# A vision block on one core: the score pass of attention in result tiles of 64 and 34 rows, a smaller selected square, the value products first, and loads moved at two stage borders

## The chip, the core and the metric

The kernel runs on one core of a Trainium2 chip. A core has TensorE (PE, matrix products, with its weight loads shown apart as PEld), VectorE (DVE), ScalarE (ACT), GpSimd (POOL) and SyncE (SP, which issues most of the DMAs). The metric is the device time of one execution in microseconds (us); lower is better. Ahead of the change it is 3210.34 us, the median of three runs.

## What is computed

64 images of 196 patch tokens and 256 channels pass through a patch embedding, one block of attention with relative positions, and a feed-forward block with a shared network and eight experts of which each token uses two.

```python
h = tok(x, W, b)                       # 64 x 196 x 256
h = h + attn(layernorm(h), ...)        # 16 heads of 16
h = h + ffn(layernorm(h), ...)         # shared network + top 2 of 8 experts

# attn, per head:
term1 = Q @ K.T                        # 196 x 196
term2 = Q @ r.T ; term4 = v @ r.T
scores = (term1 + u @ K.T + rel_shift(term2 + term4)) / sqrt(dk)
out = softmax(scores) @ V
```

`rel_shift` moves row q of the position term by an amount that depends on q, so that an element of the shifted table belongs to row q on and below the diagonal and to row q + 1 above it. In between lies one column (key q + 1) that has no position term.

## The kernel before

The program is a chain of stages with a barrier between them: `project` (embedding, norm, Q, K, V), `attend`, `route` (norm and gate), `shared_network` and `expert_networks`. Semaphores order the engines inside a stage; each engine has its own instruction list, written by hand.

**`attend`.** The work is cut in 256 slots: 64 images (index k) of four quads of heads (q). A slot has two positions, c = 0 and c = 1, for the two halves of 98 (`TILE`) query rows. Two images form a pair (index n) whose stacked operands `L`, `U` and `K` (query stack for the lower side, query stack of the next row for the upper side, key stack; 96 rows deep) are loaded by SP. There are two passes over the scores:

- The first pass (`stage_s`, six slots ahead, `LAG = 6`) finds the maximum of each query row. For each head it puts the lower alternative in `psS` and the upper alternative of the 98x98 diagonal square in `psD`. In c = 0 the columns right of the square come from `U` directly, by two products per head (L1013, L1014); in c = 1 one product of 196 columns does (L1016). A product of 4 columns (L1003) writes the column that has no key. DVE then copies `psD` over `psS` where the mask `later` says so (L930), and takes the maximum (L936). PE may write `psD` and the two banks of `psS` again only when DVE is done with them (signals `chosen` and `s_max`).
- The second pass (`stage_e`) makes the scores transposed, with the negated maxima added through two more rows of the stacks, in `psF` (diagonal square) and `psE` (L1030, L1040, L1042, L1043). ACT takes the exponential, POOL clears what the mask excludes, and `stage_v` multiplies by the values in fp32 (L1053, L1057), four heads side by side in four column groups of the array.

After the heads of an image follow its tail pieces, one per position: `mtr` (maxima transposed, L1080), `ott`, `at` and `wo` (L1088, L1097, L1103: transposes and the output projection). The transposed maxima leave `psM` by DVE (`mrow`, L958) and go by four small DMAs of SP (L776) into `L` and `U`; the second pass of the next image waits for them (`m_in`).

In one position PE's list is: `stage_s`, `stage_e`, `stage_v` (of the c = 1 half at c = 0, of the c = 0 half at c = 1), tail piece. Ahead of slot 0 there are six slots of first pass alone, with three products of zeros (`WARMING`, L1068) in each position. SP's list at the start has the stacks, tokens and residual rows of the second pair, and after these the position loop with the small DMAs of the maxima.

**`shared_network`, `expert_networks`.** PE runs three-product matmuls (`three_products`, L104) almost without a break. The experts' first rows (`ex_xT`) are loaded by transposing DMAs after the barrier between the two stages (L2066).

Of the kernel before, what the change touches and what calls it, by code (L numbers as in the profile page):

```python
# [20 lines left out]
C = 256  # L21
# [608 lines left out]
NEVER_COLUMNS = 4 * (TILE + 1) + 4 * TILE  # L630


def attend(nc, d):
# [9 lines left out]
    with early.ctx, stage(nc) as ctx:  # L643
# [24 lines left out]
        outside = sb("outside", [TILE, 4], BF16)  # L668
        later = sb("later", [TILE, TILE], U32)
# [17 lines left out]
        psS, psD = pb("psS", [TILE, 2, 512]), pb("psD", [TILE, 512])  # L687
# [12 lines left out]
        s_ok, chosen, s_max = signal("s_in_psum", 6), signal("s_selected", 4), signal("row_max", 4)  # L700
# [9 lines left out]
        rinsed = transfers("expert_rows_zeroed")  # L710

# [19 lines left out]
        with nc.Block() as block:  # L731
            @block.sync
            def _(sp):
# [19 lines left out]
                load_stacks(1, 1, 1)  # L753
                load_tokens(1, 1)
                load_h0(1, 1)
# [9 lines left out]
                def position(i, r, c):  # L765
# [5 lines left out]
                    if c == 1 and q == 2 and known(k, -1, IMAGES - 1):  # L771
                        g1, u1 = (g + 1) % 2, (r + 4) // 8 % 2
                        sp.wait_ge(mrow_ok.sem, mrow_ok.at(k + 1))
                        for dst in (L, U):
                            for part in range(2):
                                sp.dma_start(dst[u1][STACK + part:STACK + part + 1, :, g1 * S:g1 * S + S],  # L776
                                                     mrow[g1][HEADS * part:HEADS * (part + 1), :]).then_inc(m_in.sems[g1], 16)
                    if c == 1 and q == 0 and known(k, 2, IMAGES + 1):
                        store_h1(k - 2, g)
                    if c == 0 and r % 8 == 0 and known(n, 1, PAIRS - 1):  # L780
                        sp.wait_ge(e_ok.sem, e_ok.at(s - 1))
                        load_stacks(n + 1, 1 - u, 1)
                        sp.wait_ge(ev_ok.sem, ev_ok.at(k - 1))
# [18 lines left out]
            def _(pool):  # L802
# [34 lines left out]
                def position(i, r, c):  # L837
# [3 lines left out]
                    if c == 0 and r % 8 == 3 and known(n, 0, PAIRS - 1):  # L841
                        pool.wait_ge(pv_ok.sem, pv_ok.at(s - 4))
                        values(n + 1, 1 - u, 0)
                    if c == 0 and r % 8 == 5 and known(n, 0, PAIRS - 1):
# [33 lines left out]
            def _(act):  # L878
# [3 lines left out]
                def position(i, r, c):  # L882
                    s, k, n, q, g, u = where(i, r)
                    if known(s, 0, SLOTS):
# [6 lines left out]
                    if c == 0 and known(s, 1, SLOTS + 1):  # L891
                        _, k0, _, q0, g0, _ = where(i, r - 1)
                        act.wait_ge(pv_ok.sem, pv_ok.at(s - 1))
                        act.wait_ge(ott_ok.sem, ott_ok.at(k0 - 2))
                        act.activation(ot[g0][:, q0, :], psO[:, 0:S], ACT.Copy).then_inc(ot_ok.sem, 1)
# [15 lines left out]
            def _(dve):  # L911
# [4 lines left out]
                nc.vector.memset(outside[:], NEVER).then_inc(made, 1)  # L916
                nc.vector.tensor_scalar(later[:], never32[:, 0:TILE], 0.0, None, ALU.is_lt).then_inc(made, 1)
                dve.wait_ge(made, 3)

                def position(i, r, c):  # L920
                    s, k, n, q, g, u = where(i, r)
                    s1, k1, n1, q1, g1, u1 = where(i, r + LAG)
                    if known(s1, 0, SLOTS):
                        if q1 == 0 and c == 0:
                            dve.wait_ge(mch.sem, mch.at(k1 - 2))
                        for b in range(2):
                            own = psS[:, b, 0:PAIR].rearrange("p (h t) -> p h t", h=2)
                            upper = psD[:, 2 * TILE * b:2 * TILE * (b + 1)].rearrange("p (h t) -> p h t", h=2)
                            dve.wait_ge(s_ok.sem, s_ok.at(s1, 3 * c + b + 2))
                            nc.vector.copy_predicated(own[:, :, c * TILE:(c + 1) * TILE],  # L930
                                                      later[:].unsqueeze(1).broadcast_to([TILE, 2, TILE]),
                                                      upper).then_inc(chosen.sem, 1)
                        for b in range(2):
                            own = psS[:, b, 0:PAIR].rearrange("p (h t) -> p h t", h=2)[:, :, 0:S - 1 + c]
# [46 lines left out]
            def _(pe):  # L981
# [4 lines left out]
                pe.wait_ge(made, 3)  # L986
                pe.wait_ge(keys_in[0], 16 * 3)

                def stage_s(s, q, g, u, c, n):
# [5 lines left out]
                    mid, first, second = slice(g * S + c * TILE, g * S + (c + 1) * TILE), g * S, g * S + TILE  # L995
                    pe.wait_ge(chosen.sem, chosen.at(s, 2) if c else chosen.at(s - 1))
                    wide = TILE - c
# [7 lines left out]
                    last.then_inc(s_ok.sem, 1)  # L1005
                    for b in range(2):
                        pe.wait_ge(s_max.sem, s_max.at(s, b + 1) if c else s_max.at(s - 1, b + 3))
                        for j in range(2):
                            h = 4 * q + 2 * b + j
                            low, up, key = L[u][0:STACK, h], U[u][0:STACK, h], K[u][0:STACK, h]  # L1010
                            out = psS[:, b, j * S:(j + 1) * S]
                            if c == 0:
                                nc.tensor.matmul(out[:, 0:TILE], low[:, mid], key[:, first:second], start=True, stop=True)  # L1013
                                last = nc.tensor.matmul(out[:, TILE:S - 1], up[:, mid], key[:, second + 1:second + TILE], start=True, stop=True)  # L1014
# [1345 lines left out]
```

## Time and profile before

| | |
|---|---|
| median of three runs | 3210.34 us (3207.73 to 3213.12) |
| profiled execution, its own time | 3207.16 us |
| span of its trace, first to last instruction | 3205.4 us |
| PE busy | 2987.2 us, 93% of the span, 32863 matmuls |
| PE weight loads busy | 2270.1 us, 71% |
| DVE / ACT / POOL busy | 2314.7 (72%) / 1638.6 (51%) / 1894.3 us (59%) |
| granted PE clock, mean | 0.973 of full speed |

A matmul's time in the trace runs from its start to the end of its last result, and the next starts long before that end. So the distance between two starts is what a product costs in a row of products, and PE counts as busy in gaps shorter than a product's tail. "granted clock" is 1.00 for 2.4 GHz and 0.50 for 1.2 GHz. In shapes, 98*32 98x196 means: contraction over 98 rows, 32 result rows, 196 moving columns.

### The profile page before, as it was taken

The page shows a single profiled execution, that of the slowest core. Times are in us where ns is not written, and L with a number is a line of the kernel's source. Part 1 is how long each engine was busy: PE and PEld are TensorE (multiplying, and loading weights), DVE is VectorE, ACT ScalarE, POOL GpSimd, SP SyncE. Part 2 cuts the span into 40 slices and gives each one's busy share as a digit, 9 for nine tenths or more (in the row PEclk, how much of TensorE's full clock was granted, in tenths as well). Part 3 has the DMA queues.
Part 4 walks back from the last instruction along what each step waited for, and adds up shares of the span by engine and source line. Part 5 has one row for each costly group of instructions (what it writes and reads, how often), then busy time and mean ns, then how long its engine had stood idle before and what let it go on. Part 6 is the DMA issues. An engine that isn't in the chain of part 4 may idle for free. (4 is left out here: it accounts for less than half of the span.)

```text
span 3205.4 us, 84498 instructions
## 1 busy us (share of the span) xinstructions
PE 2987.2 (93%) x32863; PEld 2270.1 (71%) x32863; DVE 2314.7 (72%) x5608; ACT 1638.6 (51%) x3333; POOL 1894.3 (59%) x2103
## 2 busy tenths in 40 slices
PE   7999989599999999999999956999999899999998
PEld 6777877388888888888888722666666666666665
DVE  5888877578888888888888666875333377777775
ACT  5777666256666666666666645444444222222221
POOL 3445545456666666666666643646677066666666
PEclk9999999789999999999999979999999999999999
DMA  5776776536666555666655365233665343778432
GB/s 167 210 218 208 226 229 204 163 100 165 163 163 170 149 149 155 166 163 160 168 157 149 99 204 180 80 80 101 173 177 167 85 77 72 117 110 117 72 52 38
DMA packets 594920, 464.84 MB, mean 145 GB/s; under 512 B 289417, under 2 KB 571581, under 8 KB 594324
## 3 DMA queue, kind: packets, MB, share of 16 engines
q1 hardware_dynamic: 549816, 430.82, 50.7%
q0 software_dynamic: 44736, 29.00, 5.2%
q8 instruction: 244, 4.00, 0.5%
q14 instruction: 124, 1.02, 0.1%
HBM read 230.00 MB, written 212.77 MB: 138 GB/s over the span
## 5 line engine op out<-in xcount | busy, mean ns | idle before, releaser
L2109 POOL DMA_INDIRECT out<-ex_y,ex_rows x248 | 412.8, 1665 | 298.1 <-DVE ex_y L2212 240.0
L936 DVE TENSOR_REDUCE p_mx<-p_psS 98x2 f32<-98x390 f32 (+1 forms) x1024 | 527.3, 556 | 0.0
L887 ACT ACTIVATE p_after<-p_psF 98x392 f32<-98x392 f32 x512 | 255.0, 498 | 471.4 <-PE p_psF L1030 462.0
L890 ACT ACTIVATE p_probs<-p_psE 98x392 f32<-98x392 f32 x1024 | 449.1, 495 | 0.0
L830 POOL TENSOR_SCALAR_AFFINE_SELECT p_after<-p_after 98x392 f32<-98x392 f32 x512 | 273.7, 534 | 234.2 <-ACT p_after L887 234.0
L930 DVE COPY_PREDICATED p_psS<-p_later,p_psD 98x196 f32<-98x196 uint32 x1024 | 330.5, 362 | 108.2 <-PE p_psS L1016 100.5
L834 POOL TENSOR_SCALAR_AFFINE_SELECT p_probs<-p_probs 98x392 f32<-98x392 f32 x512 | 273.8, 535 | 85.5 <-ACT p_probs L890 80.0
L1053 PE MATMUL p_psO<-p_probs,p_v 98*32 98x196 f32 x4096 | 279.9, 346 | 1.8 <-POOL p_probs L834 1.7
L1626 ACT ACTIVATE sh_g<-sh_psG,sh_first_b 128x512 f32<-128x512 f32 (+1 forms) x200 | 135.7, 679 | 285.3 <-PE sh_psG L104 274.5
L104 PE MATMUL sh_psG<-sh_xT,sh_first_w1h 128*128 128x512 bf16 (+1 forms) x800 | 236.6, 379 | 10.8 <-DMA sh_blk<-in_blk 10.8
L1602 POOL DMA_INDIRECT scratch_xe<-sh_xs,sh_sidx x196 | 202.7, 1034 | 74.1 <-issue 53.9
L104 PE MATMUL sh_psY<-sh_first_w2h,sh_gh 128*128 128x256 bf16 x784 | 214.4, 273 | 0.0
L104 PE MATMUL sh_psY<-sh_first_w2h,sh_gl 128*128 128x256 bf16 x784 | 214.4, 273 | 0.0
L104 PE MATMUL sh_psY<-sh_first_w2l,sh_gh 128*128 128x256 bf16 x784 | 214.4, 273 | 0.0
L2146 ACT ACTIVATE ex_g<-ex_psG,ex_first_b 128x512 f32<-128x512 f32 (+1 forms) x128 | 85.6, 669 | 248.3 <-PE ex_psG L104 248.3
L541 POOL TENSOR_TENSOR p_st<-p_k,p_st 128x784 bf16<-128x784 f32 x32 | 53.6, 1674 | 267.3 <-ACT p_st L428 267.3
L2146 ACT ACTIVATE ex_g<-ex_psG,ex_b 128x512 f32<-128x512 f32 (+1 forms) x128 | 85.6, 669 | 230.9 <-PE ex_psG L104 230.9
L104 PE MATMUL p_psH<-p_wh,p_xh 128*112 128x256 bf16 x672 | 185.7, 276 | 16.9 <-DVE p_xl L454 16.9
L104 PE MATMUL p_psH<-p_wl,p_xh 128*112 128x256 bf16 x672 | 185.4, 276 | 0.0
L104 PE MATMUL p_psH<-p_wh,p_xl 128*112 128x256 bf16 x672 | 185.3, 276 | 0.0
L1057 PE MATMUL p_psO<-p_after,p_v 98*32 98x98 f32 x4096 | 182.1, 250 | 0.0
L2189 DVE TENSOR_TENSOR ex_gl<-ex_g,ex_gh 128x512 bf16<-128x512 f32 (+1 forms) x256 | 171.4, 669 | 8.8
(321 smaller groups left out, 9171.5 us busy)
## 6 DMA issues: line engine op xcount, KB each, us to landing
scratch_stack<-p_st SPq DMA_DIRECT2D x64, 784.0 KB, 6.2
scratch_xe<-p_zero SPq DMA_DIRECT2D x32, 1152.0 KB, 6.1
p_x<-in_x SPq DMA_DIRECT2D x16, 1344.0 KB, 10.5
pa_L<-scratch_stack SPq DMA_DIRECT2D x96, 196.0 KB, 4.1
pa_U<-scratch_stack SPq DMA_DIRECT2D x96, 196.0 KB, 4.3
p_L<-scratch_stack SPq DMA_DIRECT2D x96, 196.0 KB, 4.2
p_U<-scratch_stack SPq DMA_DIRECT2D x96, 196.0 KB, 4.4
p_x<-in_x SPq DMA_DIRECT2D x16, 1008.0 KB, 9.2
```

What stands on the lines that cost most here:

```text
L104: last = nc.tensor.matmul(out, a, b, start=start and k == 0, stop=stop and k == len(todo) - 1)
L830: nc.gpsimd.affine_select(after[c][:], after[c][:], pattern=[[0, 4], [-1, TILE]], compare_op=ALU.is_ge, fill=nothing, base=-2, channel_mul ...
L834: nc.gpsimd.affine_select(diagonal, diagonal, pattern=[[0, 4], [1, TILE]], compare_op=ALU.is_ge, fill=nothing, base=0, channel_multiplier= ...
L887: act.activation(after[c][:].rearrange("p h t -> p (h t)"), psF[:, 0:4 * TILE], ACT.Exp, scale=DK ** -0.5).then_inc(p_ok.sem, 1)
L890: act.activation(probs[c][:, b, :], psE[:, b, 0:PAIR], ACT.Exp, scale=DK ** -0.5).then_inc(p_ok.sem, 1)
L930: nc.vector.copy_predicated(own[:, :, c * TILE:(c + 1) * TILE], later[:].unsqueeze(1).broadcast_to([TILE, 2, TILE]), upper).then_inc(chose ...
L936: nc.vector.tensor_reduce(mx[g1][:, c, 4 * q1 + 2 * b:4 * q1 + 2 * b + 2], own, AX.X, ALU.max).then_inc(s_max.sem, 1)
L1053: nc.tensor.matmul(psO[32 * j:32 * j + 32, 0:S], v32[u][:, 2 * g + c, 4 * q + j, :], probs[c][:, j // 2, (j % 2) * S:(j % 2 + 1) * S], sta ...
L1057: last = nc.tensor.matmul(psO[32 * j:32 * j + 32, c * TILE:(c + 1) * TILE], v32[u][:, 2 * g + c, 4 * q + j, :], after[c][:, j, :], start=F ...
L1602: nc.gpsimd.indirect_dma_start(out=sent_rows(d), out_offset=bass.IndirectOffsetOnAxis(ap=sidx[:, n * BLOCK + t, k:k + 1], axis=0), in_=xs[ ...
L2109: nc.gpsimd.indirect_dma_start(out=d["out"], out_offset=bass.IndirectOffsetOnAxis(ap=rows[w][0:height, at:at + 1], axis=0), in_=y[u][0:hei ...
L2189: nc.vector.tensor_tensor(gl[v][:, m, 0:cols], g32[:, m, 0:cols], gh[v][:, m, 0:cols], ALU.subtract).then_inc(split_ok.sem, 1)
```

## The change

**First pass.** Each block of 98 result rows is cut in two tiles, rows 0 to 63 and 64 to 97 (`HALVES`), which stand in different column halves of the array. Each tile draws its own border between lower and upper: everything up to key `row + 63` comes from `L`, everything after it from `U`. Only keys `row + 2` to `row + 64` of a tile need both alternatives, and go to a square of 64 columns per head (`upper`, in `psD`). In `psS` the lower part is laid out so that this square is the same 64 columns for every row (`SQUARE` to `S`), and the column without a key is filled once at the start (memset) instead of by L1003. DVE's copy is on 98 x 2 x 64 elements, in place of 98 x 2 x 98.

**Order.** `stage_v` stands at the start of a position, ahead of `stage_s`, for slot r - 1; the tail piece stays at the end. ACT's copy of `psO` moves from the end of c = 0 to the start of c = 1.

**Loads.** At the start of `attend` the loads of the second pair come after the first image's maxima. In the loop the tokens of the next pair are loaded two slots later, behind a group of maxima, and POOL's copies of them with it. The experts' first rows, their tables, and the raw weights of expert 1 are loaded while `shared_network` still runs (`FirstRows`), the rows at its position `steps - 3`.

```diff
+HALF = 64
+HALVES = [(0, HALF), (HALF, TILE - HALF)]
+SQUARE = S - HALF
...
-                for b in range(2):
-                    own = psS[:, b, 0:PAIR].rearrange("p (h t) -> p h t", h=2)
-                    upper = psD[:, 2 * TILE * b:2 * TILE * (b + 1)].rearrange("p (h t) -> p h t", h=2)
-                    dve.wait_ge(s_ok.sem, s_ok.at(s1, 3 * c + b + 2))
-                    nc.vector.copy_predicated(own[:, :, c * TILE:(c + 1) * TILE],
-                                              later[:].unsqueeze(1).broadcast_to([TILE, 2, TILE]),
-                                              upper).then_inc(chosen.sem, 1)
+                    own = strips(psS[b])
+                    other = upper[:, 2 * HALF * b:2 * HALF * (b + 1)].rearrange("p (h t) -> p h t", h=2)
+                    dve.wait_ge(s_ok.sem, s_ok.at(s1, 2 * c + b + 1))
+                    nc.vector.copy_predicated(own[:, :, SQUARE:S], later[c][:].unsqueeze(1).broadcast_to([TILE, 2, HALF]),
+                                              other).then_inc(chosen.sem, 1)
...
                 def stage_s(s, q, g, u, c, n):
...
-                    for j in range(4):
-                        h = 4 * q + j
-                        last = nc.tensor.matmul(psD[:, j * TILE:j * TILE + wide], U[u][0:STACK, h][:, mid],
-                                                K[u][0:STACK, h][:, mid.start + 1:mid.start + 1 + wide], start=True, stop=True)
-                    if c == 1:
-                        last = nc.tensor.matmul(psD[:, 0:4 * TILE].rearrange("p (h t) -> p h t", h=4)[:, :, TILE - 1], ident16[:], outside[:],
-                                                start=True, stop=True)
+                        for at, tall in HALVES:
+                            row = c * TILE + at
+                            cut = slice(first + row, first + row + tall)
+                            count = min(HALF - 1, S - row - 2)
+                            nc.tensor.matmul(upper[at:at + tall, HALF * (j + 1) - 1 - count:HALF * (j + 1) - 1], U[u][0:STACK, h][:, cut],
+                                             K[u][0:STACK, h][:, first + row + 2:first + row + 2 + count], start=True, stop=True)
...
+                            for at, tall in HALVES:
+                                row = c * TILE + at
+                                cut = slice(first + row, first + row + tall)
+                                if c and at:
+                                    last = nc.tensor.matmul(bank[at:at + tall, left:left + S], low[:, cut], key[:, first:first + S],
+                                                            start=True, stop=True)
+                                else:
+                                    nc.tensor.matmul(bank[at:at + tall, left + SQUARE - 1 - row:left + S - 1], low[:, cut],
+                                                     key[:, first:first + row + HALF], start=True, stop=True)
+                                    last = nc.tensor.matmul(bank[at:at + tall, left:left + SQUARE - 1 - row], up[:, cut],
+                                                            key[:, first + row + HALF + 1:first + S], start=True, stop=True)
...
                 def position(i, r, c):
+                    sv, kv, nv, qv, gv, uv = where(i, r - 1)
+                    if known(sv, 0, SLOTS):
+                        stage_v(sv, nv, qv, gv, uv, c)
                     if known(s1, 0, SLOTS):
                         stage_s(s1, q1, g1, u1, c, n1)
...
                     if known(s, 0, SLOTS):
                         stage_e(s, k, q, g, u, c)
-                    sv, kv, nv, qv, gv, uv = where(i, r if c else r - 1)
-                    if known(sv, 0, SLOTS):
-                        stage_v(sv, nv, qv, gv, uv, 1 - c)
```

PE's list in the loop, where a c = 1 position with the tail piece `ott` (L1088 before, L1112 after) ends and a c = 0 position begins. Before, from the end of the second pass (L1043) on; `p_psO` is the result of `stage_v`, `p_psD` and `p_psS` begin the next first pass:

```order
L1043 MATMUL p_psE<-pa_L,pa_K 98x98
L1053 MATMUL p_psO<-p_probs,p_v 32x196 x4
L1057 MATMUL p_psO<-p_after,p_v 32x98 x4
L1088 MATMUL p_psM<-pa_ident,p_ot 98x128 x4
L1000 MATMUL p_psD<-p_K,p_U 98x98 x4
L1013 MATMUL p_psS<-p_K,p_L 98x98
L1014 MATMUL p_psS<-p_K,p_U 98x97
```

The same place of the changed list, from the end of the second pass (L1067) on:

```order
L1067 MATMUL p_psE<-p_L,p_K 98x98
L1112 MATMUL p_psM<-pa_ident,p_ot 98x128 x4
L1077 MATMUL p_psO<-p_probs,p_v 32x196 x4
L1081 MATMUL p_psO<-p_after,p_v 32x98 x4
L1022 MATMUL p_psD<-p_K,p_U 64x63
L1022 MATMUL p_psD<-p_K,p_U 34x63
```

The tail piece now stands ahead of the value products, and the first pass follows these directly, in instructions of 64 and of 34 result rows. The rest of that first pass is, after four such pairs, four times these rows, and then the second pass (L1054, still 98 result rows):

```order
L1037 MATMUL p_psS<-p_K,p_L 64x64
L1039 MATMUL p_psS<-p_K,p_U 64x131
L1037 MATMUL p_psS<-p_K,p_L 34x128
L1039 MATMUL p_psS<-p_K,p_U 34x67
L1054 MATMUL p_psF<-p_U,p_K 98x98 x4
```

In c = 1 a head has L1037 64x162, L1039 64x33 and L1034 34x196. So a position has 16 to 12 products in `psS` in place of 8 to 4, and 8 in `psD` in place of 4 or 5.

SP's list at the start of `attend`: the key rows of the second pair (L184), then before

```order
L184 DMA p_K<-in_keyrows 2x6272
L164 DMA p_L<-scratch_stack 32x1x3136 x2
L164 DMA p_K<-scratch_stack 32x1x3136
L171 DMA p_K<-scratch_stack 16x3136
L164 DMA p_U<-scratch_stack 32x1x3136 x2
L164 DMA p_L<-scratch_stack 32x1x3136
L164 DMA p_U<-scratch_stack 32x1x3136
L744 DMA p_cnext<-scratch_c 98x4x16
L744 DMA p_vraw<-scratch_v 98x4x256
L744 DMA p_vnext<-scratch_v 98x4x256
L748 DMA p_h<-scratch_h 98x4x256
L776 DMA pa_L<-p_mrow 1x16x196 x2
```

and after the same key rows now the maxima first:

```order
L184 DMA p_K<-in_keyrows 2x6272
L781 DMA pa_L<-p_mrow 1x16x196 x2
L781 DMA pa_U<-p_mrow 1x16x196 x2
L164 DMA p_L<-scratch_stack 32x1x3136 x2
L164 DMA p_K<-scratch_stack 32x1x3136
```

The twelve loads of the second pair that stood ahead of the first maxima now stand behind them.

## Rows read from the trace of the kernel before

**Rows 1.** Stretches: length, busy time (instructions) per engine, granted clock, DMA share, GB/s.
```profile
core 0: us, PE busy (x) PEld busy (x) DVE busy (x) ACT busy (x) POOL busy (x), PEclk, DMA share, GB/s
633.00:667.00 34.00, 34.00 (x365) 27.49 (x367) 18.18 (x49) 14.87 (x37) 13.03 (x24) 0.50 0.11 37
700.00:1760.00 1060.00, 1047.77 (x17760) 862.03 (x17758) 894.80 (x2602) 657.25 (x1753) 697.95 (x1187) 1.00 0.61 159
```

**Rows 2.** Waits of PE from 640 to 1860 us: total, times, longest.
```profile
PE p_psF L1030 <- DMA pa_U<-p_mrow: 10.3, 12, 1.5
PE p_psF L1030 <- DMA p_U<-p_mrow: 2.7, 6, 0.6
```

**Rows 3.** PE in order of time, a c = 1 first pass: start, us, line.
```profile
1014.85 0.35 PE L1000 MATMUL p_psD<-pa_K,pa_U 96*98 96x97 bf16 x4
1015.04 0.17 PE L1003 MATMUL p_psD<-p_outside,p_ident 98*98 98x4 bf16 x1
1015.07 0.52 PE L1016 MATMUL p_psS<-pa_K,pa_L 96*98 96x196 bf16 x4
1015.42 0.35 PE L1030 MATMUL p_psF<-p_U,p_K 98*98 98x98 bf16 x4
```

**Rows 4.** PE in order of time, from one second pass into the next first pass.
```profile
1009.87 0.35 PE L1057 MATMUL p_psO<-p_after,p_v 98*32 98x98 f32 x8
1010.15 0.65 PE L1088 MATMUL p_psM<-pa_ident,p_ot 128*98 128x128 f32 x4
...
1011.74 0.21 PE L1043 MATMUL p_psE<-p_L,p_K 98*98 98x98 bf16 x1
1011.88 0.54 PE L1053 MATMUL p_psO<-p_probs,p_v 98*32 98x196 f32 x8
1012.24 0.35 PE L1057 MATMUL p_psO<-p_after,p_v 98*32 98x98 f32 x8
1012.40 0.25 PE L1080 MATMUL p_psM<-p_ident,p_nm 98*32 98x98 bf16 x2
1012.58 0.38 PE L1000 MATMUL p_psD<-pa_K,pa_U 96*98 96x98 bf16 x4
1012.80 0.21 PE L1013 MATMUL p_psS<-pa_K,pa_L 96*98 96x98 bf16 x1
...
1012.94 0.21 PE L1014 MATMUL p_psS<-pa_K,pa_U 96*98 96x97 bf16 x1
1013.15 0.25 PE L1013 MATMUL p_psS<-pa_K,pa_L 96*98 96x98 bf16 x1
```

**Rows 5.** Groups of matmuls, 700 to 1760 us: count, busy us, mean ns.
```profile
L1057 PE MATMUL p_psO<-p_after,p_v 98*32 98x98 f32 x3624 | 159.5, 248 | 0.0
```

**Rows 6.** Groups of weight loads, the same stretch.
```profile
L1030 PEld LDWEIGHTS p_psF<-p_U,p_K 98*98 98x98 bf16 x912 | 64.5, 126 | 3.7 <-DMA p_U<-p_mrow 3.7
L1080 PEld LDWEIGHTS p_psM<-p_ident,p_nm 98*32 98x32 bf16 x112 | 10.1, 97 | 0.0
```

**Rows 7.** Groups of DVE, the same stretch.
```profile
L930 DVE COPY_PREDICATED p_psS<-p_later,p_psD 98x196 f32<-98x196 uint32 x904 | 290.5, 361 | 79.5 <-PE p_psS L1016 78.3
L936 DVE TENSOR_REDUCE p_mx<-p_psS 98x2 f32<-98x392 f32 x452 | 233.2, 557 | 0.0
```

**Rows 8.** DVE, SP and PE in order of time at the first image's maxima.
```profile
622.60 0.24 DVE L958 COPY p_mrow<-p_psM 32x196 bf16<-32x196 bf16 x1
623.25 0.39 SPq L748 DMA_DIRECT2D p_h<-scratch_h  x1
623.74 1.93 SPq L776 DMA_DIRECT2D pa_L<-p_mrow  x2
632.57 0.57 PE L1030 MATMUL p_psF<-pa_U,pa_K 98*98 98x98 bf16 x4 [5.90 <-DMA pa_U<-p_mrow]
```

**Rows 9.** DMA issues, 600 to 640 and 649 to 658 us: median us to landing.
```profile
pa_L<-p_mrow SPq DMA_DIRECT2D x2, 6.1 KB, 6.7
...
pa_L<-p_mrow SPq DMA_DIRECT2D x2, 6.1 KB, 1.9
```

**Rows 10.** SP and PE in order of time at the experts' start.
```profile
2539.17 4.04 SPq L2066 DMA_TRANSPOSE ex_xT<-scratch_xe  x2
2543.50 1.01 PE L104 MATMUL ex_psG<-ex_xT,ex_first_w1h 128*128 128x512 bf16 x2 [11.06 <-DMA ex_xT<-scratch_xe]
```

More of the change, by code:

```diff
@@ L666, in attend @@
         ident16 = sb("ident16", [TILE, TILE], BF16)
-        outside = sb("outside", [TILE, 4], BF16)
-        later = sb("later", [TILE, TILE], U32)
+        later = [sb(f"later{c}", [TILE, HALF], U32) for c in range(2)]
         wo, bo = early.wo, early.bo
@@ L685, in attend @@
         zero = sb("zero", [128, C])
-        psS, psD = pb("psS", [TILE, 2, 512]), pb("psD", [TILE, 512])
+        psS, psD = [pb(f"psS{x}", [TILE, 512]) for x in range(2)], pb("psD", [TILE, 512])
         psE, psF = pb("psE", [TILE, 2, 512]), pb("psF", [TILE, 512])
@@ L710, in attend, with strips @@
         rinsed = transfers("expert_rows_zeroed")
+        upper = psD[:, 0:4 * HALF]
+        def strips(bank):
+            return bank[:, 0:PAIR].rearrange("p (h t) -> p h t", h=2)
         def where(i, r):
@@ L883, in position @@
                     s, k, n, q, g, u = where(i, r)
+                    if c == 1 and known(s, 1, SLOTS + 1):
+                        _, k0, _, q0, g0, _ = where(i, r - 1)
+                        act.wait_ge(pv_ok.sem, pv_ok.at(s - 1))
+                        act.wait_ge(ott_ok.sem, ott_ok.at(k0 - 2))
+                        act.activation(ot[g0][:, q0, :], psO[:, 0:S], ACT.Copy).then_inc(ot_ok.sem, 1)
                     if known(s, 0, SLOTS):
@@ L985, in _ @@
                 nothing = zero[:].bitcast(BF16)
-                pe.wait_ge(made, 3)
+                pe.wait_ge(made, 12)
                 pe.wait_ge(keys_in[0], 16 * 3)
@@ L1006, in stage_s @@
                     for b in range(2):
                         pe.wait_ge(s_max.sem, s_max.at(s, b + 1) if c else s_max.at(s - 1, b + 3))
+                        bank = psS[b]
                         for j in range(2):
-                            h = 4 * q + 2 * b + j
+                            h, left = 4 * q + 2 * b + j, S * j
                             low, up, key = L[u][0:STACK, h], U[u][0:STACK, h], K[u][0:STACK, h]
[L1011 to L1014, printed above, removed]
-                            else:
-                                last = nc.tensor.matmul(out, low[:, mid], key[:, first:first + S], start=True, stop=True)
+                            for at, tall in HALVES:
[9 more added lines that the diff above has]
+                                                            key[:, first + row + HALF + 1:first + S], start=True, stop=True)
@@ L1976, in expert_networks @@
     ahead = 4
-    with stage(nc) as ctx:
+    early = FirstRows.held.pop()
+    with early.ctx, stage(nc) as ctx:
+        ctx.semaphores += early.ctx.semaphores
         def sb(x, shape, dt=F32):
@@ L1988, in transfers @@
             return Transfers(nc, ctx, weights + x, per)
[L1990 to L1992 removed]
+        xT, raw1, raw2, rawb1, rawb2 = early.xT, early.raw1, early.raw2, early.rawb1, early.rawb2
         w1h, w1l = [ready.w1h, sb("w1h", [128, 2, hidden], BF16)], [ready.w1l, sb("w1l", [128, 2, hidden], BF16)]
@@ L1999, in expert_networks @@
         y = [sb(f"y{u}", [GROUP, BLOCK, C]) for u in range(2)]
-        table = [sb(f"table{w}", [GROUP, per_table, 4]) for w in range(2)]
+        table = early.table
         absent = sb("absent", [GROUP, per_table])
```

113 lines of the change are left out of this document (66 added, 47 removed).

## The prediction

> **What bounds the kernel now.** I read the busy table by stretches first. In the loop of attention, 700 to 1760 us, PE is busy 1047.8 of 1060 us and DVE 894.8, or 84% [rows 1]. So PE sets the pace, with DVE close behind. Second come PE's waits in that stage: the only ones of size are for the small DMAs of the maxima, 10.3 + 2.7 us [rows 2]. But a wait shorter than a product's tail does not appear as idle, so third I went through PE in order of time, position by position, and compared the same stretch of code at different places. There the reader can see three things that the table hides.
>
> First, what a first pass costs when nothing is late. Its four products of 97 columns start 46 ns apart (1014.85 to 1015.04), the 4-column product takes about 33 ns, and four of 196 columns take 0.35 us to the second pass at 1015.42: 0.57 us in all [rows 3]. A c = 0 pass has twelve products of 98 columns, 0.55 us.
>
> Second, what it costs to change the width of the column groups. A last product of 98 result rows starts at 1011.74 and streams for 0.04 us; the value products, 32 rows wide, start at 1011.88: about 0.09 us of nothing. From the fp32 value products at 1009.87 to the next wide piece there are 0.28 us, although their stream of two rounds is done in 0.16 us, as the bf16 transpose that is also 32 rows wide shows (1012.24 to 1012.40). So it is the width and not the data type that costs. After such a change the first weight load is in the open too: four products of 98 columns take 0.22 us (1012.58 to 1012.80) in place of 0.18 to 0.19 [rows 3, 4]. I take 0.090 us for the drain and 0.038 us for an open load of 98 columns. An open load of 64 columns I put at 0.025.
>
> Third, hidden waits for DVE: at 1012.94 to 1013.15 PE loses 0.16 us before the second bank because DVE still has the previous position's maxima in hand [rows 4]. Over the 56 images between 700 and 1760 us, the position after `mtr` loses 0.20 us, the one before it 0.11 and the one two earlier 0.05, means of the starts read this way. That is 0.36 us per image, 23 us in 64 images. The first position of an image loses 0.27 us on average, 17 us in all, mostly for the small DMAs; only second images of a pair do, which come shortly after the loads of tokens.
>
> **The change part by part.** The sum is made on the profiled execution, 3207.2 us; the median of the runs is 3.2 us above it, which is added at the end.
>
> *First pass on PE.* Per head c = 0 had 98 + 98 + 97 columns over the whole width; now each of the two tiles streams 63 + 195. If the tiles overlap fully this saves 35 columns of 293; none of it is in `psS`. How well do they overlap? The trace has no 64-row tile. The nearest rows are the value products, four groups side by side: 453 batches of L1057 (3624 instructions in eights) fill 159.5 us, 0.352 each; less one duration, 0.248, the last of the eight starts 0.104 after the first. One round of 98 fp32 columns streams for 0.082, so three neighbours start within 0.022, or 7 to 8 ns apart [rows 5]. I take 8 ns between starts on different tiles, 5 ns plus the columns at 2.4 GHz between starts on the same tile, and starts in program order. A weight load of 98 columns lasts 126 ns, one of 32 columns 97 [rows 6], so 64 columns stream in some 28 ns.
> In c = 0 a head is 64, 131 (upper tile), 128, 67 (lower tile). Starts: 0, 32, 40, 98, next head at 106 ns; the old pair took 92. The program order makes the 131 run beside the 128, but the 64 waits for the 67 to start. In c = 1 it is 162, 33, 196: starts 0, 72, 80, next head 99, bound by the load behind the short 33; before, 88. The square costs 31 ns a head against 46. So c = 0: 4 x 31 + 3 x 106 + 126 = 568 ns, and c = 1: 124 + 3 x 99 + 162 = 583 ns. The bare streams thus gain nothing (552 and 569 before).
> To that comes a width change that was not there: first pass (64) to second pass (98). The one from the value products into the first pass was there before, and where a tail piece stands it only moves. So 0.090 + 0.038 us more per position, and 0.025 in place of 0.038 for the first load. c = 0: 25 + 568 + 128 = 721 against 38 + 552 = 590; c = 1: 736 against 607. That is +131 and +129 ns, 260 ns per slot, **+66 us** over 256 slots. Bounds: with no overhead in any spacing the passes take 453 and 500 ns, +15 us in place of +66. With the 33 ns of the 4-column product as the least distance of any two starts they take 883 and 865 ns, +220 us. I take the value products' spacing, as they too are column tiles.
>
> The Trainium skill, page "TensorEngine Tiling (Array Packing)", section "Key Properties", says that changing the tiling mode drains the engine; by this rule the change from 64 to 98 rows costs like the ones in the trace, and the rows agree for 32 to 98.
>
> *DVE.* The copy shrinks from 196 to 128 elements per row; the reduce has 557 ns for 392 elements, so I count 1 ns per element and 68 ns per copy, 0.14 us per position of the DVE chain [rows 7]. Together with PE's longer positions DVE is 0.27 us per position earlier relative to PE, more than any of the three hidden waits. **-23 us.** Without that cover they stay. Behind a late DVE stand PE's second bank and thus everything after it; next late is nothing that I see, as ACT (657) and POOL (698 of 1060 us) have a third free [rows 1].
>
> *Maxima in the loop.* The tokens are issued behind the maxima instead of just ahead, and PE arrives later. I take **-12 us** of the 17; bounds 0 and -17.
>
> *Order, ACT's copy, POOL's copies.* Cyclically value products, first pass, second pass come in the old order; only the tail piece is exchanged with the value products. ACT's copy waits for the same product. POOL copies the values two slots later and still three slots ahead of their use. 0; if POOL lost its third of free time the price would be its copy, 0.6 us per pair, 20 us.
>
> *Start of attention.* The maxima are ready at 622.84, but SP was with the second pair until 623.64, issued them from 623.74 and they landed after 6.7 us, behind those loads; PE stood for 5.90 us [rows 8, 9]. Now only the key rows stand ahead. Four issues of 0.6 us and 1.9 us to landing, as at 651 [rows 9], give 627.2; PE arrives at 626.7. So -5 us. And after the standstill PE ran at the lower level, 0.50, from 633 to 667 with no gap at all [rows 1], with 365 matmuls in 34 us, for which the loop takes 365 x 1060 / 17760 = 22 us: 12 us lost. If the stop is 0.6 us long I expect no fall, since in the loop stops of up to 1.5 us [rows 2] leave the clock at 1.00 in the mean of 1060 us [rows 1]. DVE has two fills of 98x512, one of 98x256 and seven small instructions before PE may start, +2.3 us, and saves 13 x 0.14 in the lead-in, -1.8. Sum **-16.5 us.**
>
> *Start of the experts.* The transposing DMAs were issued at 2539.17, after the barrier; PE began at 2543.50 [rows 10]. With the rows there PE can begin at about 2539.2. **-4.3 us.** SP's extra issues lie beside a queue that waits for PE. The scatter's last issues come well before SP reaches that wait, so it is free.
>
> Sum: 66 - 23 - 12 - 16.5 - 4.3 = +10.2, that is 3217.4, and with 3.2 us for the median **3220 us**, 0.3% slower.
>
> **Rivals.**
> - *No drain between 64 and 98.* Only changes from and to 32 are in the trace. Then 512 x 0.128 = 66 us fall away: 3154 us. For it speaks only that nobody has measured this pair; against it, that both other directions cost the same. Chance 0.2.
> - *Tiles overlap without overhead*, the lower bound: 51 us less, 3169 us. For it: the 8 ns are an average that may have some of the weight loads in it. 0.1.
> - *DVE's hidden waits and the DMA's stay*, for a reason I do not see, for instance because the selected bank is released no earlier. +35 us, 3255. 0.12.
> - *The clock falls at the start all the same* or once more in the loop: +12 us each, 3232. It decides from a stop of PE somewhere between 1.5 us (no fall) and 5.9 us (fall). 0.11.
> - *Each small product has a floor*, the slower side's own mechanism: in the trace a product of 4 columns costs 33 ns [rows 3]. A slot has 44 products in the first pass in place of 21. With 33 ns between any two starts the sum is +153 us more, 3373; as 1 ns per start is 44 x 256 = 11 us, the sum crosses zero near 7 ns, and at 10 ns or more nothing else of the list makes it up. Against it speak the 7 to 8 ns of rows 5. 0.12.
>
> The Trainium skill, page "TensorE: Matmul & The Clock Gate", section "Wait — 56ns, not 53.3ns?", gives a least start-to-start distance of about 25 ns however few the columns; by that figure the same working gives an estimate of +91 us over mine, 3311 us. The rows of the value products speak against it for products on different tiles.
>
> **How the numbers follow.** The likeliest case, 0.35, has its own range of 3200 to 3240 us. The overall range has to take in the case without a drain and reaches towards the floor: 3150 to 3300. A measurement can tell 0.2%, 6.4 us, from no change. Faster: no drain 0.2, full overlap 0.1, the low end of the likeliest 0.07, together 0.37. Same: 0.12 of the likeliest. Slower: 0.16 of the likeliest and the three others, 0.51.
>
> **What would show it.** Right: between the last L1034 or L1039 and the first L1054 a gap near 0.09 us beyond the stream, and four L1054 in 0.22 us; a first pass of 0.57 to 0.58 us; DVE at about 75% of the loop; the position after `mtr` no longer than others; PE's clock at 1.00 from 633 us on. Wrong: L1054 following without a gap; starts in L1022 25 ns or more apart; PE standing in `psS` waiting for the reduce. The prediction fails most easily by the spacing of the tiles.

## The result, and the profile after

The changed kernel takes 3200.1 us, the median of eight runs (3196.2 to 3206.6), against 3209.8 (3204.8 to 3216.8) for the kernel before on the same chip: a ratio of 0.9971, 95% interval 0.9959 to 0.9984. It is 0.3% faster. The forecast was 3220 us, with slower as the likeliest sign. The profiled execution took 3196.97 us, its span 3195.2, so 10.2 us less than before.

The same stretches as in [rows 1], of the kernel after:

```profile
core 0: us, PE busy (x) PEld busy (x) DVE busy (x) ACT busy (x) POOL busy (x), PEclk, DMA share, GB/s
633.00:667.00 34.00, 32.64 (x726) 24.87 (x724) 27.91 (x85) 19.13 (x50) 17.30 (x32) 1.00 0.47 119
700.00:1760.00 1060.00, 1057.47 (x22940) 824.71 (x22932) 838.98 (x2601) 662.45 (x1752) 699.21 (x1187) 1.00 0.59 158
```

From 633 to 667 us PE now runs at 2.4 GHz and issues 726 matmuls, where it ran at half of that before. DVE has gone from 84% to 79% of the loop. The groups of DVE that answer to [rows 7]:

```profile
L955 DVE TENSOR_REDUCE p_mx<-p_psS 98x2 f32<-98x390 f32 (+1 forms) x904 | 465.6, 557 | 0.0
L950 DVE COPY_PREDICATED p_psS<-p_later,p_psD 98x128 f32<-98x128 uint32 x904 | 224.8, 293 | 183.7 <-PE p_psS L1034 106.5 <-PE p_psS L1039 77.0
```

The copy is 68 ns shorter, as worked out. PE in order of time, a c = 1 position and then the first pass of a c = 0 position, for [rows 3, 4]:

```profile
1011.17 0.35 PE L1081 MATMUL p_psO<-p_after,p_v 98*32 98x98 f32 x8
1011.45 0.31 PE L1022 MATMUL p_psD<-pa_K,pa_U 96*64 96x63 bf16 x8
1011.57 0.24 PE L1034 MATMUL p_psS<-pa_K,pa_L 96*34 96x196 bf16 x1
1011.60 0.24 PE L1037 MATMUL p_psS<-pa_K,pa_L 96*64 96x162 bf16 x1
1011.65 0.25 PE L1034 MATMUL p_psS<-pa_K,pa_L 96*34 96x196 bf16 x1
1011.67 0.18 PE L1039 MATMUL p_psS<-pa_K,pa_U 96*64 96x33 bf16 x1
1011.70 0.24 PE L1037 MATMUL p_psS<-pa_K,pa_L 96*64 96x162 bf16 x1
...
1011.98 0.18 PE L1039 MATMUL p_psS<-pa_K,pa_U 96*64 96x33 bf16 x1
1012.09 0.38 PE L1054 MATMUL p_psF<-pa_U,pa_K 98*98 98x98 bf16 x4
1012.31 0.21 PE L1066 MATMUL p_psE<-pa_U,pa_K 99*98 99x98 bf16 x1
...
1013.85 0.31 PE L1022 MATMUL p_psD<-pa_K,pa_U 96*64 96x63 bf16 x8
1013.99 0.22 PE L1037 MATMUL p_psS<-pa_K,pa_L 96*34 96x128 bf16 x2
1014.03 0.23 PE L1039 MATMUL p_psS<-pa_K,pa_U 96*64 96x131 bf16 x2
1014.08 0.22 PE L1037 MATMUL p_psS<-pa_K,pa_L 96*34 96x128 bf16 x2
...
1014.30 0.22 PE L1039 MATMUL p_psS<-pa_K,pa_U 96*64 96x131 bf16 x2
1014.46 0.38 PE L1054 MATMUL p_psF<-pa_U,pa_K 98*98 98x98 bf16 x4
```

Three things are to be seen. Between the last product of the first pass and the first L1054 lie 0.11 us (1011.98 to 1012.09) after a product of only 33 columns, and four L1054 take 0.22: the drain and the open load are there. But the 34-row product L1034 starts at 1011.57, ahead of the 64-row L1037 that stands before it in the list, and follows its own like every 0.08 us, which is just its 196 columns. And a head of the c = 0 pass takes 0.09 us (1013.99 to 1014.08), where 0.106 was reckoned. The two tiles run side by side, each at its own pace.

The start went otherwise. Waits of PE from 587 to 712 us, first before, then after:

```profile
PE p_psD L1000 <- DVE p_later L917: 15.5, 1, 15.5
PE p_psF L1030 <- DMA pa_U<-p_mrow: 5.9, 1, 5.9
```

```profile
PE p_psD L1022 <- DVE p_later L937: 27.1, 1, 27.1
PE p_psF L1054 <- DMA pa_U<-p_mrow: 0.6, 1, 0.6
```

The stop for the maxima is gone, but PE waits 11.6 us longer for DVE's masks. DVE in order of time:

```profile
603.23 4.44 DVE L931 TENSOR_SCALAR p_later<-pa_never 64x63 uint32<-64x63 f32 x2
607.74 0.18 DVE L934 TENSOR_SCALAR p_later<-pa_never 34x33 uint32<-34x33 f32 x1
607.88 5.43 DVE L937 TENSOR_SCALAR p_later<-pa_never 34x64 uint32<-34x64 f32 x1
```

And POOL in the same time:

```profile
602.27 5.32 POOL L877 MEMSET p_K<- 3x6272 bf16 x1
607.94 5.32 POOL L877 MEMSET p_U<- 3x6272 bf16 x1
```

Of DVE's mask instructions the long ones end within 0.1 us of a fill by POOL, at 607.67 against 607.59 and at 613.31 against 613.26. The one that ran between the two fills took 0.18 us.

Last, the experts begin as reckoned; PE waited 7.1 us in place of [rows 10]'s 11.1:

```profile
2505.76 5.06 SPq L1225 DMA_TRANSPOSE xa_xT<-scratch_xe  x2
2531.98 1.03 PE L104 MATMUL ex_psG<-xa_xT,ex_first_w1h 128*128 128x512 bf16 x2 [7.13 <-DVEq L2263]
```

**Where the 10.2 us came from.** I took the starts of `mtr` as marks; between two of them lies one image. The mark at 712.21 us is at 704.06 after; from there 55 images take 1031.77 and 1032.53 us; from the last mark to the experts' first matmul it is 799.52 and 795.39. So everything up to the first mark brought 8.2 us (of which 0.6 already lay ahead of `attend`), the loop cost 0.8, the experts' start brought 4.1, and behind it 1.3 were lost.

### The profile page after: what moved, and what is told of

Read it like the earlier page. It is cut to its first block and busy times, and to the rows that moved or that the text cites. A ratio compares the mean times of both kernels' runs of the same rounds, so it can differ in the third digit from the quotient of the medians.

```text
span 3195.2 us, 96283 instructions
## 1 busy us (share of the span) xinstructions
PE 2986.1 (93%) x38751; PEld 2216.4 (69%) x38751; DVE 2260.9 (71%) x5617; ACT 1644.5 (51%) x3333; POOL 1893.5 (59%) x2103
## 3 DMA queue, kind: packets, MB, share of 16 engines
q14 instruction: 124, 1.02, 0.1%
## 5 line engine op out<-in xcount | busy, mean ns | idle before, releaser
L950 DVE COPY_PREDICATED p_psS<-p_later,p_psD 98x128 f32<-98x128 uint32 x1024 | 255.8, 293 | 208.8 <-PE p_psS L1034 120.7
L104 PE MATMUL sh_psG<-sh_xT,sh_first_w1h 128*128 128x512 bf16 (+1 forms) x800 | 236.7, 379 | 11.1 <-DMA sh_blk<-in_blk 11.1
```

What stands on the lines that cost most here:

```text
L104: last = nc.tensor.matmul(out, a, b, start=start and k == 0, stop=stop and k == len(todo) - 1)
L950: nc.vector.copy_predicated(own[:, :, SQUARE:S], later[c][:].unsqueeze(1).broadcast_to([TILE, 2, HALF]), other).then_inc(chosen.sem, 1)
```

## The experiments

All times are ratios to the kernel before, with their 95% intervals, from runs on the same chip; "image" is the mean distance of two `mtr` marks in the trace. 0.001 is 3.2 us.

| kernel | ratio | image, us |
|---|---|---|
| before | 1 | 18.76 |
| after | 0.9971 (0.9959 to 0.9984) | 18.77 |
| loads_only | 0.9866 (0.9844 to 0.9888) | 18.52 |
| no_tiles | 0.9871 (0.9849 to 0.9893) | 18.53 |
| values_last | 1.0070 (1.0051 to 1.0090) | 19.44 |
| masks_first | 0.9932 (0.9919 to 0.9946) | 18.78 |
| wide_copy | 0.9979 (0.9968 to 0.9989) | 18.82 |
| alternate | 0.9979 (0.9967 to 0.9991) | 18.81 |
| blocked | 0.9986 (0.9975 to 0.9998) | 18.95 |
| part_64 | 1.0064 (1.0041 to 1.0086) | 19.07 |
| sel_64 | 0.9937 (0.9916 to 0.9957) | 18.72 |
| loads_mrow | 0.9860 (0.9843 to 0.9877) | 18.51 |

### The three parts apart

The change has three parts: tiles (with masks and copy), order, loads. The first of three kernels has the loads alone, `FirstRows` and the later tokens among them:

```diff
# loads_only
-                load_stacks(1, 1, 1)
-                load_tokens(1, 1)
-                load_h0(1, 1)
...
+                    if c == 1 and r == -2:
+                        load_stacks(1, 1, 1)
+                        load_tokens(1, 1)
+                        load_h0(1, 1)
```

> The kernel before, with the moved loads alone: second pair behind the first maxima, tokens two slots later, experts' first rows during the shared network. First pass, order and masks are the old ones. Theory: start -17 us (5 of standing, 12 of clock), experts -4, waits for the maxima in the loop -12, waits for VectorE stay: 3210 - 33 = 3177 (3170 to 3190). Rival 1: at the start something else holds TensorE long enough that the clock falls again: 3189. Rival 2: the waits for VectorE go too, as the small DMAs' delays were behind them: 3155.

3170.8 us, 42 us less than before; the two profiled executions lie 35.6 us apart. The parts are near what was expected. The mark that lies at 712.21 us before lies at 693.06 here, 19.2 us earlier, of which some 18 are the start's. An image is 0.235 us shorter, 15 us in all, of which 0.196 in the first position alone (mean of its first pass 0.821 to 0.625 us), the place of the DMAs of the maxima. The position behind `mtr` kept its wait for DVE (first pass 0.793 us both times).

```diff
# no_tiles: the changed kernel with the first pass, masks and copy of before
-for at, tall in HALVES:
...
+last = nc.tensor.matmul(psD[:, j * TILE:j * TILE + wide], U[u][0:STACK, h][:, mid],
+                        K[u][0:STACK, h][:, mid.start + 1:mid.start + 1 + wide], start=True, stop=True)
```

> The changed kernel with its first pass as before (98 rows wide, copy of 98 columns, old masks); the order with the values first and all moved loads stay. Theory: the tiles cost TensorE 38 us (0.045 us more in each first pass, drain included, 0.035 us of open load behind it, 512 times, less what the tail pieces give back) and the mask set-up 9 us, and the waits for VectorE were removed by the order and the loads, not by the shorter copy: 3200 - 38 - 9 = 3153, with some waits left 3158 (3150 to 3168). Rival 1: the waits hid behind the longer first pass and come back, +23 us: 3178. Rival 2: the tiles are where the gain of the change is: 3200 or more.

3175.5 us: the theory by sign, the first rival by size. The tiles, with their masks and their copy, make the kernel slower, by 0.0100, 32 us. PE waits for DVE less than before, not never: the first pass behind `mtr` takes 0.68 us, where one with nothing late takes 0.59. Positions with nothing late show the tiles' price: c = 1 positions 2.40 against 2.33 and 2.87 against 2.79 us, the first position 1.89 against 1.84. In parts: the first pass takes 0.606 against 0.59 us (c = 0) and 0.645 against 0.606 (c = 1), what follows up to the next piece 0.037 more each. That is 4 x 0.053 + 4 x 0.077 = 0.52 us per image, 33 us.

These 33 us are not the same 32 us. The mean image differs by only 0.24 us (18.77 against 18.53), 15.5 us in 64 images: in three positions no_tiles loses 0.09 to 0.11 us more than the tiled kernel, in one in the first pass (behind `mtr`), in two ahead of the tail piece. Most of the rest of the 32 us is the start: from DVE's first instruction in `attend` to the mark at 704.06 us it is 104.0 us, to the same mark of no_tiles 91.5, and the masks explain most of these 12.5 us, as masks_first shows below.

```diff
# values_last
-                        stage_v(sv, nv, qv, gv, uv, c)
...
                         stage_e(s, k, q, g, u, c)
+                    sv, kv, nv, qv, gv, uv = where(i, r if c else r - 1)
+                    if known(sv, 0, SLOTS):
+                        stage_v(sv, nv, qv, gv, uv, 1 - c)
```

> The changed kernel with the old order (value products behind the second pass, ACT's copy of their result at its old place); tiles and loads stay. Theory: between two transposes or the wo product and the first pass in tiles there is then one more change of width in six of eight positions, 6 x 0.125 x 64 = 48 us, and the waits for VectorE at the position after the transposed maxima come back, 10 to 23 us: 3260 (3240 to 3275). Rival: the order is worth nothing by itself, as the prediction had it: 3200 within 5.

3238.6 us, just below what I expected. The order is worth 0.0099, 32 us, to the tiled kernel (42 us between the two profiled executions), and nothing measurable to the untiled one (0.9871 against 0.9866). Its trace at an `ott`:

```profile
1012.22 0.64 PE L1112 MATMUL p_psM<-pa_ident,p_ot 128*98 128x128 f32 x4
1012.79 0.31 PE L1022 MATMUL p_psD<-pa_K,pa_U 96*64 96x63 bf16 x8
```

The transposes need 0.57 us to the first pass; before, where both were full width, 0.48 in the mean. Four of the six positions with a full-width tail piece are longer by 0.13 to 0.15 us in the median (2.54 against 2.41, 3.00 against 2.87), the other two by 0.02, and the two without by 0.01 at most. But I had also expected the waits for DVE, and they did not come: the pass behind `mtr` takes 0.605 us. With the longer positions and the shorter copy DVE is in time, in either order.

### How tiles share the array

```diff
# alternate
-for at, tall in HALVES:
+for n_part, (at, tall) in ((0, HALVES[0]), (0, HALVES[1]), (1, HALVES[0]), (1, HALVES[1])):
```

> The changed kernel, with the products of a head in psS listed in turn between the tiles: 64, 128 (lower tile), 131, 67 columns in place of 64, 131, 128, 67; c = 1 is as it was. Theory: each tile starts its own products when it is free, whatever stands ahead in the list for the other tile; 0 us, within 2. Rival, the rule of the prediction (starts in the order of the list): a head takes 92 to 99 ns in place of 106 in c = 0, -11 us.

The difference from the changed kernel is +0.0008, within what can be measured, and the c = 0 pass takes 0.606 us as before the edit. The rival's 11 us do not show.

```diff
# blocked
-for j in range(2):
-    ...
-    for at, tall in HALVES:
+for at, tall in HALVES:
+    for j in range(2):
```

> The changed kernel, but in each bank of psS all products of the 64-row tile stand in the list ahead of all products of the 34-row tile. Theory: a tile's product starts when its own tile is free, ahead of products of the other tile that stand earlier in the list, and this reaches at least four products far; then nothing changes, 0 to +10 us. Rival, starts in the order of the list as in the prediction: the two tiles hardly overlap, a bank takes 366 ns in place of 212, +0.31 us per position, +160 us. Between them, if products start out of order but only one or two ahead: +40 to +100.

0.0015 more, 5 us. The expectation's 160 us for the order of the list are too many: they take the tiles wholly one behind the other. By the prediction's own spacings the last product of a tile still runs beside the first of the other; starts in list order then give passes of about 720 and 750 ns in place of 568 and 583, some 80 us. The c = 0 pass of blocked:

```profile
1012.84 0.31 PE L1022 MATMUL p_psD<-pa_K,pa_U 96*64 96x63 bf16 x8
1012.99 0.24 PE L1037 MATMUL p_psS<-pa_K,pa_L 96*64 96x64 bf16 x2
1013.02 0.24 PE L1039 MATMUL p_psS<-pa_K,pa_U 96*64 96x131 bf16 x2
1013.08 0.23 PE L1037 MATMUL p_psS<-pa_K,pa_L 96*64 96x64 bf16 x2
...
1013.46 0.38 PE L1054 MATMUL p_psF<-pa_U,pa_K 98*98 98x98 bf16 x4
```

Each row of two holds one product of each tile, although in the list the four of the 64-row tile stand first. The pass takes 0.62 us where it took 0.61. So a product starts when its own column tile is free, at least four places ahead of its turn. The Trainium skill, page "TensorE: Matmul & The Clock Gate", section "The mechanism", says under what overlaps that matmuls start and end strictly in the order of the program. These runs disagree for the starts of products on different column tiles: in strict order blocked would have lost some 80 us, the estimate above from this kernel's rows; it lost 5. Ends were not measured.

### The price of a change of width

```diff
# part_64: second pass (and wo) in two tiles
-last = nc.tensor.matmul(psF[:, j * TILE:(j + 1) * TILE], K[u][0:ROWS, h][:, mid], ...)
+for at, tall in HALVES:
+    last = nc.tensor.matmul(psF[at:at + tall, j * TILE:(j + 1) * TILE], K[u][0:ROWS, h][:, part], ...)
```

> The changed kernel, with the second pass and the last product of attention (attn times wo) in tiles of 64 and 34 result rows too. Four of the eight positions of an image (the one without a tail piece, the one with the transposed maxima, the two with wo) have one change of width less; in the four with the other transposes the change only moves. Theory: a change costs 0.09 us of drain and 0.035 us of open load, so 4 x 0.125 x 64 = 32 us less, and as VectorE then comes close again, -25 us (between -32 and -10). Rival: between 64 and 98 rows there is no such price, and the changed kernel's first pass is merely slower by its many products; then splitting the second pass gains nothing, 0 to +15 us.

0.0093 more than the changed kernel, 30 us, where 25 less were expected, and for a reason on neither side. The trace, from the first into the second pass:

```profile
1011.12 0.23 PE L1039 MATMUL p_psS<-pa_K,pa_U 96*64 96x131 bf16 x2
1011.16 0.36 PE L1056 MATMUL p_psF<-p_U,p_K 98*34 98x98 bf16 x8
1011.33 0.52 PE L1068 MATMUL p_psE<-p_L,p_K 98*34 98x196 bf16 x8
...
1015.19 0.37 PE L1085 MATMUL p_psO<-p_after,p_v 98*32 98x98 f32 x5 [0.31 <-issue]
```

The gap between the passes is gone: 0.04 us in place of 0.16 at the same place (1014.30 to 1014.46). The medians of the eight positions add up to 18.22 us against 18.74, so the change of width costs what was said, 0.13 us each. But PE stands still for "issue", that is, for no semaphore that the profile shows: 31 us in 32 stops between 700 and 1740 us, against 2.4 us in six after. The mean image lies 0.85 us above those medians, 54 us in 64 images; what is beyond the 32 stops lies in shorter stops and waits that are not taken apart here. The loop, and 5 us with one of the stops in them (977.89 to 979.82):

```profile
700.00:1760.00 1060.00, 1017.71 (x27422) 790.12 (x27419) 821.27 (x2552) 652.46 (x1720) 686.80 (x1167) 0.99 0.58 157
974.80:979.80 5.00, 3.10 (x97) 2.47 (x93) 3.80 (x14) 2.60 (x7) 3.06 (x6) 1.00 1.00 323
```

The kernel's instructions come by DMA too. One of its two instruction queues has 244 packets before, 290 after and 334 here, and between 700 and 1760 us:

```profile
q8 instruction: 217, 3.56, 1.5%
```

These are 217 packets of 16 KB for 54841 matmuls and weight loads, 253 each; before and after it is 252 and 253 (141 and 181 packets). So this queue brings PE's list. And each of the 32 stops ends 1.20 to 1.62 us after one of its packets has landed, as do the 19 of sel_64 below and the six of after (1.19 to 1.50 us), while only 9% of all moments of the loop lie so. PE stood still because its next instructions had not come. What made them late is open. In the 5 us ahead of a stop the DMA engines were busy for 0.89 in the mean, against 0.58 in the loop, but for 0.98 or more in only 13 of the 32 and for 0.55 in the lowest; no run changes the data traffic alone.

```diff
# sel_64, with masks_first's edit
+SPLIT = (0, 3, 5, 7)
+halves = HALVES if 2 * q + c in SPLIT else [(0, TILE)]
...
-for at, tall in HALVES:
+for at, tall in halves:
```

> The changed kernel with POOL's fills behind the masks (3191) and with the second pass in tiles only in the four positions where it saves a change of width (no tail piece, transposed maxima, two with wo, these too in tiles). TensorE's list grows by half of what it grew with tiles everywhere, where TensorE then stood still 43 us for its instructions. Theory: the gain of 32 us is kept and the standing grows faster than the list, as it is 4 us in the changed kernel and 43 with all tiles: here some 12 us: 3171 (3160 to 3182). Rival: the standing is in proportion to the instructions added, 20 us and 20 us of smaller stops between them: 3195 or more.

0.0005 above masks_first, its right comparison, so the theory's 20 us of gain are missing and the rival is nearer: the gain and the stops (12 us in 19, and smaller ones that don't show) cancel. The median image is 18.42 us, the mean 18.72.

### The copy, and the masks

```diff
# wide_copy: psD and the masks at 98 columns per head
-nc.vector.copy_predicated(own[:, :, SQUARE:S], later[c][:].unsqueeze(1).broadcast_to([TILE, 2, HALF]),
+nc.vector.copy_predicated(own[:, :, S - TILE:S], masks[c][:].unsqueeze(1).broadcast_to([TILE, 2, TILE]),
```

> The changed kernel, but VectorE's selecting copy covers 98 columns per head again (the 34 extra ones have a mask of zeros and change nothing): 361 ns in place of 293. Theory: the shorter copy is what removed TensorE's hidden waits for VectorE; with the long copy VectorE is busy 85% of the loop, the waits before the second bank come back, +15 us (between +5 and +36). Rival: the order or the later loads removed the waits; then 0 to +3 us.

0.0008 more than the changed kernel, 3 us: the rival's size, not the theory's 15. In the trace 0.05 us per image, all of it where a pass waits for DVE (behind `mtr`: 0.649 against 0.606 us). The short copy is worth little while PE is slowed by the tiles.

```diff
# masks_first
 pool.wait_ge(made_v32, 4)
+pool.wait_ge(made, 12)
 for n, (dst, column, value) in enumerate(((K[1], TILE, 1.0), (U[1], TILE - 1, NEVER))):
```

> The changed kernel, but POOL fills the corner rows of the second pair (its two fills of 3x6272, 5.3 us each) only when VectorE's masks are made. Theory: in the changed kernel VectorE's mask instructions of 64x63 (4.44 us for two) and 34x64 (5.43 us) end each within 0.1 us of one of these fills, so they stand still while POOL fills; alone they last 0.2 us each. Then TensorE starts attention about 9 us earlier, and the time falls by 9 us, by 7 at least. Rival: such an instruction is slow by itself (few rows, from partition 64, a change of type); then nothing changes, 0 to +2 us.

0.0039 less, 12 us. DVE:

```profile
605.11 0.23 DVE L932 TENSOR_SCALAR p_later<-pa_never 64x63 uint32<-64x63 f32 x2
605.54 0.19 DVE L938 TENSOR_SCALAR p_later<-pa_never 34x64 uint32<-34x64 f32 x1
```

0.23 us in place of 4.44, and 0.19 in place of 5.43. PE starts 3.9 us behind DVE's first instruction of the stage, in place of 13.4. So the instructions are fast and POOL's fills held them. The Trainium skill, page "GPSIMD Engine Reference", section "8. Key points", says that POOL shares its SBUF interfaces with VectorE and that they contend when VectorE works in a 2-port mode or with two SBUF inputs; the trace agrees as far as contention goes, and puts 4 to 5 us on instructions of 0.2, which have one SBUF input each; their mode it does not show. DVE's fills of `psS`, 1.02 us for two, ran beside POOL's without any loss.

```diff
# loads_mrow, from loads_only
 nc.gpsimd.memset(zero[:], 0.0).then_inc(zeroed, 1)
+pool.wait_ge(made, 3)
...
-nc.vector.tensor_copy(mrow[(g + 1) % 2][:], psM16[0:2 * HEADS, 0:S]).then_inc(mrow_ok.sem, 1)
+act.activation(mrow[(g + 1) % 2][:], psM16[0:2 * HEADS, 0:S], ACT.Copy).then_inc(mrow_ok.sem, 1)
```

> The kernel with the moved loads alone (3171 us), with two steps taken from its trace: POOL's fill of the value tiles waits for VectorE's masks (VectorE's two mask instructions end within 0.1 us of that fill), and the copy of the transposed maxima is made by ScalarE in place of VectorE. Theory: 1.5 us at the start; in the loop VectorE is 0.24 us late at the position after the transposed maxima and 0.07 and 0.07 us at the two around it, and the copy costs it 0.24 us just there, so TensorE gains 0.2 us per image, 13 us: 3157 (3150 to 3163). Rival: VectorE only moves its lateness elsewhere, or ScalarE is late with the next exponentials: 3168 to 3175.

The same time as loads_only within the intervals (0.9860 against 0.9866), so the rival, though DVE's first two instructions at the start took 0.21 and 0.20 us in place of 1.86 and 1.78. The first pass behind `mtr` still takes 0.79 us. The reason is in DVE's list: the maxima for which PE waits there are computed ahead of the copy that I moved. It could not help.

## Why the prediction was wrong

**What bounds the kernel**: right. PE's list set the pace in every kernel.

**First pass, +66 us**: wrong, and this is the step that failed. Measured are +33 us, half, from the positions of after and no_tiles in which nothing is late. The drain and the open load were right (0.11 us to L1054, 0.22 for four of them, and 0.13 us per change when removed in part_64). So was the distance on one tile: 64 + 131 columns are 81 ns, and a head takes 90. Wrong was "starts in program order" with 8 ns from tile to tile: alternate and blocked show that a start does not wait for the other tile's. From it came 106 ns a head, and passes of 568 and 583 ns. With nothing late they take, open load and drain included, 0.606 and 0.645 us, against 0.683 and 0.698 by my working: 0.13 us too much per slot, which is the 33 us. The rival "tiles overlap without overhead" described this better; the floor of 33 ns was far off, as eight L1022 start within 0.12 us.

**DVE, -23 us**: about right. The loop as a whole cost 0.9 us in 64 images; with the tiles' 33 and the maxima's -12.5 this leaves -20, a remainder and no measurement; after against no_tiles leaves -18. values_last shows that tiles and copy alone remove the wait behind `mtr`, and wide_copy that the copy's part is only 3 us. So most of the -23 is PE's own lengthening, behind which the wait for DVE disappears, and not a gain of DVE. DVE's share of the loop is 79%, not 75%; the prediction's own 68 ns for 904 copies would have given 79%.

**Maxima in the loop, -12 us**: right; loads_only shows 12.5.

**Order, 0**: right for the untiled kernel, and in the sum no harm. But the text left out that the order is what keeps the number of changes at one more per position. With the old order the tiles and masks would have cost 66 us (0.0204, values_last against loads_only), not 32.

**Start, -16.5 us**: it was -7.5. The stop shrank from 5.9 to 0.6 us and the clock stayed up, both as said. The term that was mis-sized is the masks: +2.3 us in the prediction, +11.4 measured (PE's first product 2.0 us behind the stage's first DVE instruction before, 13.4 after). I counted DVE's instructions by their work. But the kernel before already shows it:

```profile
600.68 1.86 DVE L915 CAST p_ident<-pa_ident 98x98 bf16<-98x98 f32 x1 [13.24 <-PEq L51]
600.82 1.78 DVE L917 TENSOR_SCALAR p_later<-pa_never 98x98 uint32<-98x98 f32 x1
600.64 1.85 POOL L808 MEMSET p_v<- 98x1024 f32 x2
```

DVE's first two instructions in `attend` end at 602.54 and 602.60, just behind a fill by POOL that ends at 602.49. I took their time for their size; without the fill, in loads_mrow, they take 0.21 and 0.20 us.

**Experts, -4.3 us**: right, 4.1.

So +0.3% became -0.3% by two errors of opposite sign, -33 us in the first pass and +9 at the start, and small ones.

## What to carry to other kernels

- A change of a few parts is best tried part by part: here the moved loads alone give 1.3%, a kernel faster than both (3170.8 us), and the tiles with their masks take 1% back.
- Count the changes of tile width in a cycle of TensorE's list, and place the pieces so that those of one width are neighbours. Each change cost 0.13 us here; the order of the pieces decided whether the tiles with their masks cost 32 or 66 us.
- When an instruction is to stand beside others, look in the trace for two that end together on different engines. That, and not its size, was the price of the masks.

## What the runs showed that I had not expected

- Products on different column tiles start independently of the list, at least four places ahead; splitting one costs 4 to 5 ns on its own tile and nothing on the other.
- POOL's fill of 3x6272 holds a DVE tensor_scalar from SBUF to SBUF for as long as it lasts (4.44 and 5.43 us in place of 0.2), and does not hold DVE's fills in PSUM.
- With 27400 matmuls in place of 22900 in 1060 us TensorE lost 31 us in 32 stops, each of which ended 1.2 to 1.6 us after a packet of its instructions had landed. A fuller list can cost more than the gap that it closes.
